# Network one, layer 0: the transposed masked attention made from the symmetric exponential instead of by TensorE

## What was changed

In the two steps of layer 0 the scores are only added (one operation over both graphs) and the exponential is taken without a bias, so that `prob` is symmetric for each graph. PE no longer transposes `delta`; DVE instead multiplies `prob` with the transposed adjacency `adjT`, which SyncE now also loads for network one, into the tile `u`, and masks that. The diagonal comes from `delta` in SBUF instead of from PSUM, and is taken after the low half `aT_lo` instead of before it. Layer 1 stays as it was.

```diff
@@ sync
+            def load_adjT(i, s):
+                sp.dma_start(adjT[s][:], adj_t_g[bass.ds(i * STREAMS + s, 1)].rearrange("a p b d -> (a p) b d")
+                             ).then_inc(adjT_loaded[s], 16)
...
+                sp.wait_ge(aT_ready, a_adjT_used)
+                load_adjT(it + 1, 0)
+                sp.wait_ge(aT_ready, b_adjT_used)
+                load_adjT(it + 1, 1)
@@ tensor, step
-                transpose_attn(it, k, first)
+                if k % STEPS >= STREAMS:
+                    transpose_attn(it, k)
                 transpose_o(it, k + 1)
@@ tensor, context
+                if k % STEPS < STREAMS and not first:
+                    pe.wait_ge(ctx_done, after(it, k, G, 0))
                 pe.wait_ge(aT_hi_ready, after(it, k, 1, 1))
                 pe.wait_ge(diag_done, after(it, k, G, b + 1))
@@ scalar, exponential
+                if k % STEPS < STREAMS:
+                    act.wait_ge(u_ready, after_group(it, group_of(k), 1, 1))
+                    for b in range(G):
+                        act.activation(prob[:, b, :], u[:, b, :], ACT.Exp, scale=SCALE,
+                                       accum_out=z_sum[:, b:b + 1]).then_inc(exp_done, 1)
+                    return
@@ vector, score_sum (score_max before)
+                if k % STEPS < STREAMS:
+                    dve.wait_ge(mirror_psum, after(it, k, 1, 1))
+                    dve.tensor_tensor(u[:], ps_u[:, :, 0, :], u_cross[:].bitcast(F32), ALU.add).then_inc(u_ready, 1)
+                    return
                 carried_wait(mirror_psum, after(it, k, 1, 1))
                 for b in range(G):
                     dve.tensor_tensor_reduce(u[:, b, :], ps_u[:, b, 0, :], u_cross[:, b, :].bitcast(F32), 1.0, LOWEST,
                                              ALU.add, ALU.max, row_max[:, b:b + 1]).then_inc(max_done, 1)
@@ vector, attn_diagonal
-                carried_wait(aT_psum, after(it, k, 1, 1))
+                if k % STEPS < STREAMS:
+                    carried_wait(delta_done, after(it, k, G, G))
+                else:
+                    carried_wait(aT_psum, after_group(it, group_of(k), 1, 1))
                 for b in range(G):
-                    dve.tensor_tensor_reduce(delta_diag[:, b, :], ps_aT[:, b, :], ident, 1.0, 0.0,
+                    source = delta if k % STEPS < STREAMS else ps_aT
+                    dve.tensor_tensor_reduce(delta_diag[:, b, :], source[:, b, :], ident, 1.0, 0.0,
                                              ALU.mult, ALU.add, diag[:, b:b + 1]).then_inc(diag_done, 1)
@@ vector, mask_attn
-                dve.wait_ge(aT_psum, after(it, k, 1, 1))
-                a = ps_aT[:].unsqueeze(2).to_broadcast([P, G, 2, S])
+                if k % STEPS < STREAMS:
+                    s = k % STREAMS
+                    dve.wait_ge(adjT_loaded[s], loads_until(it, group_of(k)))
+                    dve.wait_ge(exp_done, after(it, k, G, G))
+                    dve.tensor_tensor(u[:], prob[:], adjT[s][:], ALU.mult).then_inc(deltaT_done, 1)
+                    dve.wait_ge(deltaT_done, after_group(it, group_of(k), 1, 1))
+                    a = u[:].unsqueeze(2).to_broadcast([P, G, 2, S])
+                else:
+                    dve.wait_ge(aT_psum, after_group(it, group_of(k), 1, 1))
+                    a = ps_aT[:].unsqueeze(2).to_broadcast([P, G, 2, S])
                 mask = const[:, C_UPPER:C_UPPER + 2, :].unsqueeze(1).to_broadcast([P, G, 2, S])
                 dve.tensor_tensor(aT[:], a, mask, ALU.mult).then_inc(aT_ready, 1)
@@ vector, step
                 proj_bias(it, k, 2)
                 proj_bias(it, k, 3)
                 mask_attn(it, k)
-                attn_diagonal(it, k)
+                if k % STEPS >= STREAMS:
+                    attn_diagonal(it, k)
                 if k in (2, 3):
                     x_shift_of(it, k)
                 attn_low(it, k)
+                if k % STEPS < STREAMS:
+                    attn_diagonal(it, k)
                 proj_bias(it, k, 4)
```

More of the change, by code:

```diff
@@ L99, in __init__ @@
         self.done = done
-Done = namedtuple("Done", "w_hi_ready w_lo_ready x_loaded adj_loaded hT_lo_ready max_done proj_out ctx_done proj_psum "
+Done = namedtuple("Done", "w_hi_ready w_lo_ready x_loaded adj_loaded adjT_loaded aT_ready hT_lo_ready max_done proj_out ctx_done proj_psum "
                           "o_ready res_o_ready scaled_ready x1_ready res_loaded c_shift_ready c_shift c_rstd")
@@ L137, in __init__, with network_one @@
         self.x1_stored = [ctx.enter_context(nc.semaphore(f"x1_stored{s}")) for s in range(STREAMS)]
-def network_one(nc, sems, shared, x, adj, weights, rows, columns, consts, x1):
+def network_one(nc, sems, shared, x, adj, adj_t, weights, rows, columns, consts, x1):
     iters = x.shape[0] // (G * STREAMS)
@@ L144, in network_one @@
     x_in, x_res, x_out, adj_in = shared.x_in, shared.x_res, shared.x_out, shared.adj_in
-    ctx_o, hT_halves, x_o = shared.ctx_o, shared.hT_halves, shared.x_o
+    ctx_o, hT_halves, x_o, adjT = shared.ctx_o, shared.hT_halves, shared.x_o, shared.adjT
     ident = const[:, C_IDENT, :]
@@ L149, in network_one @@
     adj_g = adj.rearrange("(i b) p d -> i p b d", b=G)
+    adj_t_g = adj_t.rearrange("(i b) p d -> i p b d", b=G)
     with ExitStack() as ctx:
@@ L223, in network_one @@
         adj_loaded = [sem(f"adj_loaded{s}") for s in range(STREAMS)]
+        adjT_loaded = [sem(f"adjT_loaded{s}") for s in range(STREAMS)]
+        u_ready, deltaT_done = sem("u_ready"), sem("deltaT_done")
         x1_stored = shared.x1_stored
@@ L285, in sync @@
             load_adj(0, 1)
+            for s in range(STREAMS):
+                load_adjT(0, s)
             for i in range(3, 6):
@@ L294, in turn @@
             def turn(it, load_next):
-                a_adj_used, a_normed, a_summed, b_adj_used, b_normed, b_summed = (
+                a_adjT_used, b_adjT_used, a_adj_used, a_normed, a_summed, b_adj_used, b_normed, b_summed = (
                     sp.to_reg(v) for v in (
+                        after(it, 0, 1, 1), after(it, 1, 1, 1),
                         after(it, 2, G, G), after(it, 4, 1, 1), after_group(it, 0, G, G),
                         after(it, 3, G, G), after(it, 5, 1, 1), after_group(it, 1, G, G)))
+                sp.wait_ge(aT_ready, a_adjT_used)
+                load_adjT(it + 1, 0)
+                sp.wait_ge(aT_ready, b_adjT_used)
+                load_adjT(it + 1, 1)
                 sp.wait_ge(delta_done, a_adj_used)
@@ L378, in project, with transpose_attn @@
                 low_passes(pe, ps_w[:, n % 3, 0:D], pairs).then_inc(proj_psum, 1)
-            def transpose_attn(it, k, first=False):
+            def transpose_attn(it, k):
                 pe.wait_ge(delta_done, after(it, k, G, G))
-                if not first:
-                    pe.wait_ge(ctx_done, after(it, k, G, 0))
+                pe.wait_ge(ctx_done, after(it, k, G, 0))
                 for b in range(G):
@@ L386, in transpose_attn, with context @@
                 last.then_inc(aT_psum, 1)
-            def context(it, k, b):
+            def context(it, k, b, first=False):
                 pairs = [(aT_hi[:, b, m, :], aT_lo[:, b, m, :], proj_hi[:, b, m, :], proj_lo[:, b, m, :])
                          for m in range(2)]
+                if k % STEPS < STREAMS and not first:
+                    pe.wait_ge(ctx_done, after(it, k, G, 0))
                 pe.wait_ge(aT_hi_ready, after(it, k, 1, 1))
@@ L411, in step @@
                 project(it, k, 5, first)
-                context(it, k, 0)
-                context(it, k, 1)
+                context(it, k, 0, first)
+                context(it, k, 1, first)
                 if not last:
@@ L492, in exponential @@
             def exponential(it, k):
-                act.wait_ge(exp_bias_ready, after(it, k, 1, 1))
+                if k % STEPS < STREAMS:
[4 more added lines that the diff above has]
+                    return
+                act.wait_ge(exp_bias_ready, after_group(it, group_of(k), 1, 1))
                 for b in range(G):
@@ L709, in hT_low, with score_sum @@
                 last.then_inc(hT_lo_ready, 1)
-            def score_max(it, k):
+            def score_sum(it, k):
+                if k % STEPS < STREAMS:
+                    dve.wait_ge(mirror_psum, after(it, k, 1, 1))
+                    dve.tensor_tensor(u[:], ps_u[:, :, 0, :], u_cross[:].bitcast(F32), ALU.add).then_inc(u_ready, 1)
+                    return
                 carried_wait(mirror_psum, after(it, k, 1, 1))
@@ L716, in score_max @@
                                              ALU.add, ALU.max, row_max[:, b:b + 1]).then_inc(max_done, 1)
-                dve.wait_ge(max_done, after(it, k, G, G))
+                dve.wait_ge(max_done, after_group(it, group_of(k), G, G))
                 dve.tensor_scalar(exp_bias[:], row_max[:], -SCALE, None, ALU.mult).then_inc(exp_bias_ready, 1)
@@ L757, in step @@
                 proj_bias(it, k, 0)
-                score_max(it, k)
```

(9 more changed lines are left out.)

## The program it belongs to

```python
def layer(h, params):
    wl, b_l, ws, b_s, wr, b_r, g, beta = params
    u = jnp.einsum('bid,bjd->bij', h, h) / temper          # temper = sqrt(384)
    a = jax.nn.softmax(u, axis=-1)
    delta = a * adjacency_matrix
    attn = delta / (jnp.sum(delta, axis=-1, keepdims=True) + 1e-10)
    hl = h @ wl.T + b_l
    hs = h @ ws.T + b_s
    hr = h @ wr.T + b_r
    diag_a = jnp.diagonal(attn, axis1=1, axis2=2)
    ctx = (jnp.einsum('bij,bjd->bid', attn * upper, hl) + diag_a[..., None] * hs
           + jnp.einsum('bij,bjd->bid', attn * lower, hr))
    mean = ctx.mean(-1, keepdims=True)
    var = ctx.var(-1, keepdims=True)
    o = (ctx - mean) / jnp.sqrt(var + LN_EPS) * g + beta
    return (jax.nn.relu(o), None)
...
h = jnp.maximum(_layernorm(x, axis=-1), 0.0)
x = x + _L0_gnn_ref(h, adj, ...)      # network one, two layers
h = jnp.maximum(_layernorm(x, axis=-1), 0.0)
x = x + _L1_gnn_ref(h, adj, ...)      # network two, two layers
```

## Baseline

| quantity | value |
|---|---|
| time, median of 3 runs | 1745.37 us (1745.22 to 1747.42) |
| the profiled execution's own time | 1746.31 us |
| its span in the profile | 1744.3 us |
| PE busy | 1724.9 us (99%), 11800 instructions |
| DVE busy | 1437.2 us (82%), 3940 |
| ACT busy | 1023.1 us (59%), 2158 |
| POOL busy | 733.0 us (42%), 931 |
| chain that ended last | PE 97%, POOL 1% |
| granted TensorE clock, mean | 0.996 of full speed |

### Profiler output for the unedited kernel

How to read it: one execution, slowest core, us unless ns; L and a number is a source line. 1 busy time by engine, 2 the same in 40 slices (tenths; PEclk the granted TensorE clock), 3 DMA queues, 4 the chain that set the end, 5 groups by cost and what they waited for, 6 DMA issues and landing times.

```text
span 1744.3 us, 37446 instructions
## 1 busy us (share of the span) xinstructions
PE 1724.9 (99%) x11800; PEld 1713.2 (98%) x11800; DVE 1437.2 (82%) x3940; ACT 1023.1 (59%) x2158; POOL 733.0 (42%) x931
## 2 busy tenths in 40 slices
PE   8999999999999999999999999999999999999996
PEld 8999999999999999999999999999999999999996
DVE  7888888888888888888878888888888888888886
ACT  5565555566555655565665566656565655666564
POOL 4655566655566555668712221222222122211222
PEclk9999999999999999999999999999999999999998
DMA  5110111111111101121222201222011210212210
GB/s 204 58 45 30 60 51 57 42 40 50 51 57 60 42 30 60 51 98 42 74 62 64 66 24 45 66 64 66 24 52 59 66 63 26 64 45 66 63 41 19
DMA packets 82247, 98.16 MB, mean 56 GB/s; under 512 B 5168, under 2 KB 80560, under 8 KB 82224
## 3 DMA queue, kind: packets, MB, share of 16 engines
q1 hardware_dynamic: 81504, 96.63, 17.4%
q10 hardware_dynamic: 720, 1.25, 0.2%
HBM read 72.69 MB, written 25.17 MB: 56 GB/s over the span
## 4 chain that ended last, share of the span: by engine, by line
PE 97%; POOL 1%; issue 0%; ACT 0%; DMA 0%; DVE 0%; ACTq 0%; DVEq 0%; SPq 0%; POOLq 0%
PE n_ps_w L71 11%; PE n_ps_w L81 11%; PE n_ps_w L76 11%; PE n_ps_wh L71 8%; PE n_ps_wh L76 8%; PE n_ps_wh L1042 8%; PE n_ps_ctx L76 4%; PE n_ps_ctx L81 4%; PE n_ps_lin L76 4%; PE n_ps_lin L81 4%; PE n_ps_lin L71 4%; PE n_ps_ctx L71 4%; PE n_ps_u L356 3%; PE n_ps_u L1063 3%; PE n_ps_u L1064 3%; PE n_ps_u L1065 3%
## 5 line engine op out<-in xcount | busy, mean ns | idle before, releaser
L561 POOL TENSOR_TENSOR n_proj_lo<-n_proj,n_proj_hi 128x384 fp32r<-128x384 f32 x256 | 261.5, 1024 | 60.7 <-ACT n_proj_hi L480 60.4
L1227 POOL TENSOR_TENSOR n_c_sigma<-n_c_var,n_half 128x2 f32<-128x2 f32 x64 | 44.5, 695 | 564.7 <-DVE n_c_var L1329 564.7
L71 PE MATMUL n_ps_w<-n_w_hi,hT_halves 128*128 128x384 f32 x1152 | 271.0, 343 | 0.0
L81 PE MATMUL n_ps_w<-n_w_lo,hT_halves 128*128 128x384 f32 x1152 | 262.2, 335 | 0.0
L76 PE MATMUL n_ps_w<-n_w_hi,hT_halves 128*128 128x384 f32 x1152 | 262.1, 335 | 0.0
L480 ACT ACTIVATE n_proj_hi<-n_proj 128x384 fp32r<-128x384 f32 x256 | 132.9, 519 | 162.3 <-DVE n_proj L741 161.2
L741 DVE TENSOR_TENSOR n_proj<-n_ps_w,row 128x384 f32<-128x384 f32 x256 | 142.1, 555 | 82.4 <-PE n_ps_w L81 77.3
L76 PEld LDWEIGHTS n_ps_w<-n_w_hi,hT_halves 128*128 128x128 f32 x1152 | 205.7, 188 | 0.0
L81 PEld LDWEIGHTS n_ps_w<-n_w_lo,hT_halves 128*128 128x128 f32 x1152 | 205.6, 188 | 0.0
L71 PEld LDWEIGHTS n_ps_w<-n_w_hi,hT_halves 128*128 128x128 f32 x1152 | 194.5, 189 | 0.0
L1163 ACT ACTIVATE n_wh_hi<-n_ps_wh 128x512 fp32r<-128x512 f32 x192 | 113.4, 591 | 95.7 <-PE n_ps_wh L1042 95.4
(11 more groups left out here) (148 smaller groups left out, 4800.6 us busy)
## 6 DMA issues: line engine op xcount, KB each, us to landing
x_in<-x SPq DMA_DIRECT2D x64, 384.0 KB, 4.1
x_res<-x SPq DMA_DIRECT2D x64, 384.0 KB, 3.7
x<-x_out SPq DMA_DIRECT2D x32, 384.0 KB, 2.8
out<-x_out SPq DMA_DIRECT2D x32, 384.0 KB, 2.8
adj_in<-adj SPq DMA_DIRECT2D x64, 128.0 KB, 3.6
n_w_raw<-weights SPq DMA_DIRECT2D x8, 576.0 KB, 5.9
adjT<-adj_t SPq DMA_DIRECT2D x32, 128.0 KB, 2.6
w_raw<-weights SPq DMA_DIRECT2D x3, 576.0 KB, 11.3
```

The lines of the kernel that those rows point to most:

```text
L71: pe.matmul(out, a_hi, b_hi, start=(i == 0), stop=False)
L81: last = pe.matmul(out, a_hi, b_lo, start=False, stop=(i == len(pairs) - 1))
L561: pool.tensor_tensor(proj_lo[:, b, m], proj[:, b, m], proj_hi[:, b, m].bitcast(F32), ALU.subtract).then_inc(proj_lo_ready, 1)
```

## Forecast, written ahead of the run

TensorE, busy for 99% of the span, was taken to bound the kernel. Sixteen rounds of 2.3 us are 37 us; less 7 us and some overlap, about +27 us: 1772 us, between 1737 and 1812.

## Measured

Change in run time: +2.5%.

The changed kernel takes 1788.79 us (median of 4 runs, 1788.44 to 1789.7); the kernel before takes 1745.36 us beside it. The ratio is 1.0248, with a 95% interval of 1.0234 to 1.0261: 43 us slower. The profiled span is 1787.7 us, at a mean granted TensorE clock of 0.996, as before.

The account below looks back on a forecast made before the run.

Parts of the forecast that it names:

- The saving in TensorE: Two transposes fewer on TensorE in each of 32 steps, 0.21 us a pair, 7 us if nothing else holds it up.
- some overlap: An unsized deduction, beside the 7 us, from the 37 us of sixteen rounds, leaving about +27 us.
- The first stream's step: Layer 0, the other stream than the step worked out: more slack at the scores but busier GpSimd, estimated 0.8 us slower.
- The second stream's step: Layer 0, the step worked out: product and mask wait for GpSimd, low half of hT 1.5 to 2 us later; about 1.5 us.
- The strongest way to the other side: VectorE gets turns between GpSimd's operations, waits fall into its idle time, the 7 us stay: 1738 us; faster had 0.27.

## Afterwards

### Why the prediction of slower was right, and where it was short

The prediction was 1772 us, between 1737 and 1812, with 0.65 for slower. Measured were 1788.79 us, 43 us more than before, where +27 were forecast.

**The main cause.** The change moved VectorE's triangular mask and diagonal of layer 0 from PSUM to SBUF, so that both of their operands lie in SBUF. Such operations wait here until GpSimd's running operation is through. The mask took 1.387 us instead of 0.681, each diagonal up to 1.09 instead of 0.28, and TensorE, busy for 99% of the span before, waited for them in nearly every step of layer 0. With GpSimd's low halves and its scaling and shifting of x_out in network one cut from 384 columns to 2, the changed kernel took 1742.57 us; the same cut in the kernel before left it at 1744.49. With mask and diagonal reading a PSUM tile, and GpSimd at full work, it took 1755.48 us: 33 of the 43 us are these two operations' waits.

The Trainium skill, SBUF — State Buffer, section "Who interferes with whom", says that a VectorE instruction with two SBUF inputs contends with a GpSimd instruction that reads SBUF, and that one with at most one SBUF input, outside its two-port modes, does not. This case agrees on both: the same mask took 1.387 us from SBUF and, reading a PSUM tile instead, 0.692 us beside the same work of GpSimd.

**The saving in TensorE: the step was named, its size was too large.** The prediction took 0.21 us for each of 32 pairs of transposes, 7 us, less "some overlap". With GpSimd light, where no wait for it hides the saving, the changed kernel was only 1.9 us below the kernel before. The first stream's step fell from 13.31 to 13.09 us, the full saving, 3.5 us in 16 rounds; the second stream's stood at 13.29 against 13.30, and the step of layer 1 behind it rose from 13.31 to 13.40, which takes 1.4 us away again. In the second stream's step the chain over the product, the mask, ScalarE's high halves and the low half of hT ends just at the next scores, and uses the saving up.

**The second stream's step: near in size, in part by luck.** Its cost was put at about 1.5 us, because the low half of hT would come late for the next scores. Worked out from the timeline before, the low half of aT was to end near 411.6 and the diagonal near 412.1 us, with the low half of hT 1.5 to 2 us later than its 412.83. In the changed kernel, set back by the 19.76 us by which TensorE's fifth projections differ in the two timelines (430.44 against 410.68), they ended at 411.67, 412.07 and 414.35. A low half of hT that is 1.5 to 2 us later, with 0.5 us of slack, gives 1.0 to 1.5 us, of which the prediction took the upper end; the step cost 1.23. The turns were otherwise than forecast. The product was to wait for one GpSimd operation and the mask for the next, until 410.3; but the product hardly ever waited (median 0.414 us), and only the mask did. It still ended at 410.21, because the product started late, at 408.37 on the clock of the timeline before: the two maskings of prob ahead of it took 1.02 and 1.09 us, where they took 0.69 and 0.28 before. The prediction put no price on this, and that the two errors cancel is luck. The two maskings before, then after:

```profile
405.35 0.69 DVE L727 CUSTOM_DVE_ANT_0 n_delta<-n_prob,adj_in 128x128 f32<-128x128 f32 x1
...
405.96 0.28 DVE L727 CUSTOM_DVE_ANT_0 n_delta<-n_prob,adj_in 128x128 f32<-128x128 f32 x1
```

```profile
425.23 1.02 DVE L755 CUSTOM_DVE_ANT_0 n_delta<-n_prob,adj_in 128x128 f32<-128x128 f32 x1
...
426.18 1.09 DVE L755 CUSTOM_DVE_ANT_0 n_delta<-n_prob,adj_in 128x128 f32<-128x128 f32 x1
```

**The first stream's step: the term that was mis-sized.** It was estimated at 0.8 us, without a working, because it has more slack at the scores; it cost 1.35, and that is already net of the 0.21 us that the transposes save, which the prediction took off separately (0.8 less 0.21 is 0.59). TensorE was held mostly ahead of the context, where it waits for the first diagonal: from the scores to the context it took 12.31 us instead of 11.20, and from there to the next scores 2.35 instead of 2.11. Behind the low half the diagonal meets GpSimd's scaling of x_out, which runs without a gap in this step, and each of the two diagonals waits for one operation: 1.08 us instead of 0.28. With the diagonal alone read from PSUM this step fell by 0.96 us and the time by 19, to 1770.12. The prediction had named the diagonal among the operations that may wait but priced no wait of it here. This term is 12 of the 16 us between the forecast of +27 and the measured +43. The 3 us taken off for overlap did not show either, and the step of layer 1 behind costs 1.4.

**The strongest way to the other side** was that VectorE gets its turns and the waits fall into its idle time, at 1738 us. The run with a light GpSimd, 1742.57 us, comes nearest to it. It did not come about, since the waits lie between the exponential and the context, where VectorE's idle time is itself a wait (0.77 us for ScalarE's high half of aT).

**What stays open.** With mask and diagonal from PSUM the kernel is still 9 us above the one before. Nearly all of it lies in the second stream's step of layer 0: 13.85 us against 13.30 before, 8.8 us in 16 rounds. What the trace shows there: both maskings of prob wait for GpSimd (711 ns in the mean between 100 and 800 us, 548 before), GpSimd's two low halves coming without a gap, probably because each exponential is 0.1 us shorter; the added product of 0.41 us; and the diagonal behind the low half, where before it ran while VectorE waited for ScalarE. These three were not separated, and the diagonal ahead of the low half was not tried. With GpSimd light the product and the diagonal behind the low half were still there, the maskings did not wait (0.28 us each), and the step took 13.29 us: this much is lost only beside a GpSimd at full work. The loads of adjT stood unchanged in the run with the light GpSimd, so they cost nothing that can be seen.

### What to carry to other kernels

Before moving a VectorE operand from PSUM to SBUF, look at what GpSimd does at that moment. In this kernel an operation with one PSUM operand ran at its own length beside it, and one with two SBUF operands could wait for a GpSimd operation each time it was issued. So the number of such operations counts, and not only their size: splitting one in two made it worse. When TensorE bounds a kernel, what an instruction removed from it is worth is its start-to-start distance, and only while the chain that feeds TensorE next is not already at its end.

### What the runs showed of the hardware that I had not expected

- Splitting the mask of 512 elements into two operations of 256 turned 1.39 us into 1.12 and 1.23 us in the first stream's steps and into 0.43 and 1.24 us in the second's, and the time rose from 1788.79 to 1818.8 us. About 13 of these 30 us came behind TensorE's longer waits, in stretches where the granted clock was lower (0.60 in the one looked at).
- The wait was the same every time: 1382 to 1399 ns in 32 steps, 0.70 us above the 0.691 of the undisturbed mask. A likely reason, not shown, is that GpSimd's turn comes as the product ends, so that the mask finds it at the same point always: in the first stream's steps GpSimd's low half beside the product is stretched (1.27 us against 1.02), in the second's hardly (1.04). A constant duration does not mean that an operation is free of waits.
- The wait goes both ways: GpSimd's pair of low halves took 2.04 us before and 2.70 beside the product and the mask. The Trainium skill, SBUF — State Buffer, section "SBUF: two separate sides", calls the pair of ports that the two engines share an exclusive lock that the first to start holds for the whole instruction. The turns taken in these timelines agree with it; the mask's wait, 0.70 us, is shorter than the 1.02 us of one of GpSimd's low halves, which had begun 0.20 us ahead of it in the second stream's step.
